# Normalising x on ScalarE, statistics one group earlier, and keys' parts on GpSimd in the projection stage

## The diff under test

Statistics of a group are taken one turn earlier (a fifth step `s`, group u+3; one more turn ahead). VectorE no longer normalises x: it makes rstd and shift = -mean * rstd, and ScalarE computes x * rstd + shift. On ScalarE the root comes right after the squares and values, then the normalisation, then sdev of the next group, then the queries' parts. The high parts of the keys go from ScalarE to GpSimd, which now works keys first and queries after them. On VectorE the statistics stand between the sum over squares and the reciprocal of the root.

```diff
@@ VectorE
-            def body(a, b, c, d):
+            def body(s, a, b, c, d):
                 if c:   # cosine and sine products
                 ...
                 if a:
                     g, odd = a
                     once(dve, normed, g)
+                    dve.wait_ge(sdev_made, g + 1)
+                    nc.vector.reciprocal(rstd, sdev).then_inc(rstd_made, 1)
+                    dve.wait_ge(rstd_made, g + 1)
+                    nc.vector.scalar_tensor_tensor(out=shift, in0=moments.rearrange("p (t k) -> p t k", k=2)[:, :, 0], scalar=-1.0,
+                                                   in1=rstd, op0=ALU.mult, op1=ALU.mult).then_inc(shift_made, 1)
+                if c:
+                    g, odd = c
+                    dve.wait_ge(turned, g + 1)
+                    once(dve, k_low, g)
+                    once(dve, q_low, g)
+                    ...            # the four products' sums: rotated
+                if b:
+                    g, odd = b
+                    dve.wait_ge(squared, 2 * g + 2)
+                    nc.vector.tensor_reduce(ssum, ...).then_inc(summed, 1)
+                if s:
+                    ...            # bn_stats, bn_aggr of group u+3: mom_made
-                if a:
-                    ...
-                    for j in range(GT):
-                        ins = nc.vector.tensor_scalar(xn[odd][:, j * P:(j + 1) * P], m.x[:, ds(g * GN + j * P, P)],
-                                                      moments[:, 2 * j:2 * j + 1], rstd[:, j:j + 1], ALU.subtract, ALU.mult)
-                    ins.then_inc(normed, 1)
                 if b:   # reciprocal of the root, normalised queries and keys
                 ...
@@ GpSimd
                 if c:
                     g, odd = c
+                    pool.wait_ge(rotated, g + 1)
+                    once(pool, qk_turned[QUADS - 1], g - 1)
+                    pool.sem_inc(k_go, 1)
+                    nc.gpsimd.tensor_copy(part[odd][1][:, :, 0::2], bcast(rot_h[1], 2, 2)).then_inc(k_high, 1)
+                    pool.wait_ge(k_high, g + 1)
+                    nc.gpsimd.tensor_tensor(part[odd][1][:, :, 1::2], ..., ALU.subtract).then_inc(k_low, 1)
                     pool.wait_ge(q_high, g + 1)
                     nc.gpsimd.tensor_tensor(part[odd][0][:, :, 2:4], ..., ALU.subtract).then_inc(q_low, 1)
-                    pool.wait_ge(k_high, g + 1)
-                    nc.gpsimd.tensor_tensor(part[odd][1][:, :, 1::2], ..., ALU.subtract).then_inc(k_low, 1)
@@ ScalarE
-                if a:   # sdev
                 if b:   # squares and values, two halves
+                if b:
+                    act.wait_ge(summed, g + 1)
+                    nc.scalar.activation(sroot, ssum, ACT.Sqrt, ...).then_inc(rooted, 1)
+                if a:
+                    act.wait_ge(shift_made, g + 1)
+                    once(act, xn_saved[odd], (g - odd) * 8)
+                    once(act, x_turned, g - 1)
+                    for j in range(GT):
+                        ins = nc.scalar.activation(xn[odd][:, j * P:(j + 1) * P], m.x[:, ds(g * GN + j * P, P)], ACT.Identity,
+                                                   bias=shift[:, j:j + 1], scale=rstd[:, j:j + 1])
+                    ins.then_inc(normed, 1)
+                if s:
+                    ...            # sdev of group u+3
                 if c:   # high parts of the queries
-                if b:   # root
-                if c:
-                    nc.scalar.activation(part[odd][1][:, :, 0::2], bcast(rot_h[1], 2, 2), ACT.Copy).then_inc(k_high, 1)
                 if d:   # two copies of turned parts, copy of turned x, two more
```

More of the change, by code:

```diff
@@ L112, in project_phase @@
         stats, moments = sb("stats", GT * 6), sb("moments", GT * 2)
-        sdev, rstd, pad = sb("sdev", GT), sb("rstd", GT), sb("pad", 1)
+        sdev, rstd, shift, pad = sb("sdev", GT), sb("rstd", GT), sb("shift", GT), sb("pad", 1)
         xn = [sb(f"xn{i}", GN) for i in range(2)]
@@ L146, in project_phase @@
         xn_saved = [sem(f"xn_saved{i}") for i in range(2)]
-        stat_made, mom_made, sdev_made, rstd_made = (sem(n) for n in ("stat_made", "mom_made", "sdev_made", "rstd_made"))
+        stat_made, mom_made, sdev_made, rstd_made, shift_made = (
+            sem(n) for n in ("stat_made", "mom_made", "sdev_made", "rstd_made", "shift_made"))
+        k_go = sem("k_go")
         squared = sem("squared")
@@ L174, in turn @@
             def turn(u, odd, inner=False):
-                body(*[(u + d, (odd + d) % 2) if inner or 0 <= u + d < GROUPS else None for d in (2, 1, 0, -1)])
-            for u in range(-2, 1):
+                body(*[(u + d, (odd + d) % 2) if inner or 0 <= u + d < GROUPS else None for d in (3, 2, 1, 0, -1)])
+            for u in range(-3, 1):
                 turn(u, u % 2)
@@ L204, in body @@
                     once(dve, normed, g)
+                    dve.wait_ge(sdev_made, g + 1)
[8 more added lines that the diff above has]
+                    once(dve, q_low, g)
+                    cs = qcos.rearrange("p (t w h s d) -> p t w h s d", t=GT, w=2, s=2, d=HD // 2)
+                    sn = qsin.rearrange("p (t w h s d) -> p t w h s d", t=GT, w=2, s=2, d=HD // 2)
+                    for w in range(2):
+                        r = rot[w].rearrange("p (t h s d) -> p t h s d", t=GT, s=2, d=HD // 2)
+                        nc.vector.tensor_tensor(r[:, :, :, 0], cs[:, :, w, :, 0], sn[:, :, w, :, 1], ALU.add)
+                        ins = nc.vector.tensor_tensor(r[:, :, :, 1], cs[:, :, w, :, 1], sn[:, :, w, :, 0], ALU.subtract)
+                    ins.then_inc(rotated, 1)
+                if b:
+                    g, odd = b
+                    dve.wait_ge(squared, 2 * g + 2)
+                    nc.vector.tensor_reduce(ssum, sq.rearrange("p (n d) -> p n d", d=HD), AX.X, ALU.add).then_inc(summed, 1)
+                if s:
+                    g, odd = s
                     if isinstance(g, int) and g < 2:
@@ L217, in body @@
                     ins.then_inc(mom_made, 1)
-                if c:
[L219 to L228, removed]
-                if a:
[L230 to L235, removed]
-                    for j in range(GT):
-                        ins = nc.vector.tensor_scalar(xn[odd][:, j * P:(j + 1) * P], m.x[:, ds(g * GN + j * P, P)],
-                                                      moments[:, 2 * j:2 * j + 1], rstd[:, j:j + 1], ALU.subtract, ALU.mult)
-                    ins.then_inc(normed, 1)
-                if b:
-                    g, odd = b
-                    dve.wait_ge(squared, 2 * g + 2)
-                    nc.vector.tensor_reduce(ssum, sq.rearrange("p (n d) -> p n d", d=HD), AX.X, ALU.add).then_inc(summed, 1)
                 if b:
@@ L328, in _, with body @@
         def _(pool):
-            def body(a, b, c, d):
+            def body(s, a, b, c, d):
                 if c:
                     g, odd = c
+                    pool.wait_ge(rotated, g + 1)
[3 more added lines that the diff above has]
+                    pool.wait_ge(k_high, g + 1)
+                    nc.gpsimd.tensor_tensor(part[odd][1][:, :, 1::2], bcast(rot_h[1], 2, 2), part[odd][1][:, :, 0::2],
+                                            ALU.subtract).then_inc(k_low, 1)
                     pool.wait_ge(q_high, g + 1)
@@ L334, in body @@
                                             ALU.subtract).then_inc(q_low, 1)
-                    pool.wait_ge(k_high, g + 1)
-                    nc.gpsimd.tensor_tensor(part[odd][1][:, :, 1::2], bcast(rot_h[1], 2, 2), part[odd][1][:, :, 0::2],
-                                            ALU.subtract).then_inc(k_low, 1)
             nc.gpsimd.memset(m.ident, 0.0).then_inc(const_made, 1)
@@ L379, in body @@
                                              ACT.Copy).then_inc(v_kept[h], 1)
+                if b:
+                    g, odd = b
+                    act.wait_ge(summed, g + 1)
+                    nc.scalar.activation(sroot, ssum, ACT.Sqrt, bias=m.eps_rms[:, 0:1], scale=1.0 / HD).then_inc(rooted, 1)
+                if a:
+                    g, odd = a
+                    act.wait_ge(shift_made, g + 1)
[6 more added lines that the diff above has]
+                if s:
+                    g, odd = s
+                    act.wait_ge(mom_made, g + 1)
+                    nc.scalar.activation(sdev, moments.rearrange("p (t k) -> p t k", k=2)[:, :, 1], ACT.Sqrt,
+                                         bias=m.eps_ln[:, 0:1]).then_inc(sdev_made, 1)
                 if c:
```

## The program it belongs to

```python
xn = _layernorm(x, axis=-1)                     # x: (4, 1024, 128); eps 1e-5
q = (xn @ Wq.T).reshape(B, T, 16, 8)            # 16 sub-heads of 8
k = (xn @ Wk.T).reshape(B, T, 16, 8)
v = (xn @ Wv.T).reshape(B, T, 8, 16)
q = apply_rotary(rmsnorm(q), cos, sin)
k = apply_rotary(rmsnorm(k), cos, sin)
# causal softmax attention in pairs of sub-heads, then x = x + s * g,
# then a linear attention with 8 experts (top 2) in layer 1
```

## Baseline

| what | value |
|---|---|
| profiled execution: time, span | 804.85 us, 803.1 us |
| busy: PE, DVE, ACT, POOL | 628.2, 553.0, 491.7, 357.1 us |
| projection stage, until the barrier | 0 to about 122 us |
| start of the cosine product (L199) in turns 2, 3, 4 | 62.20, 73.04, 83.88 us |
| busy from 60 to 90 us: PE, DVE, ACT, POOL | 20.91, 28.33, 22.89, 11.14 us |
| TensorE's granted clock from 60 to 90 us | 0.77 |
| ScalarE's root (L387), then keys' parts start | 0.40 us, 0.31 us after the root's start |
| two copies of turned parts (L359) in one row | 1.92 us |
| GpSimd's lower parts, queries and keys (L333, L336) | 2.12 us each |

### One profiled run, no edit

One profiled execution on the slowest core, in us unless ns is written; L12 is line 12 of the kernel. 1 busy time (PEld: TensorE's weight loads), 2 busy tenths in 40 slices (PEclk: granted clock), 3 DMA queues, 4 the chain that ended last, 5 costly groups with the idle time before them and its releaser, 6 DMA issues. The chain is left out here.

```text
span 803.1 us, 14052 instructions
## 1 busy us (share of the span) xinstructions
PE 628.2 (78%) x4241; PEld 323.5 (40%) x4242; DVE 553.0 (69%) x1372; ACT 491.7 (61%) x859; POOL 357.1 (44%) x512
## 2 busy tenths in 40 slices
PE   3647656999999999999999728877769877998820
PEld 1334441333333333333333315666546445655510
DVE  3999945779797979797977656575625444585734
ACT  2257775999999999999999523434334333444430
POOL 0233443444444444444443222227736776665643
PEclk9577875999999999999999957867879999999965
DMA  7000009910000000000000040012212222334241
GB/s 187 13 26 14 26 1 166 160 39 28 26 26 26 26 26 26 26 26 26 26 27 2 1 157 27 27 41 73 61 44 85 76 69 75 100 92 131 69 127 52
DMA packets 52993, 45.30 MB, mean 56 GB/s; under 512 B 5952, under 2 KB 47232, under 8 KB 52704
## 3 DMA queue, kind: packets, MB, share of 16 engines
q1 hardware_dynamic: 47232, 35.00, 17.2%
q0 software_dynamic: 4544, 9.35, 3.4%
q10 hardware_dynamic: 1184, 0.56, 0.3%
HBM read 15.72 MB, written 16.59 MB: 40 GB/s over the span
## 5 line engine op out<-in xcount | busy, mean ns | idle before, releaser
L699 ACT ACTIVATE attend_prob<-attend_ring 128x1024 f32<-128x1024 f32 (+1 forms) x320 | 280.1, 951 | 16.4 <-PE attend_ring L841 14.2
L646 POOL TENSOR_SCALAR_AFFINE_SELECT attend_prob<-attend_prob 128x256 f32<-128x256 f32 x256 | 117.3, 482 | 146.1 <-ACT attend_prob L699 145.5
L861 PE MATMUL attend_ps_o<-attend_prob,attend_v_slot 128*32 128x512 f32 (+3 forms) x1536 | 158.2, 500 | 0.0
L841 PE MATMUL attend_ring<-attend_qk_slot 32*128 32x512 f16 (+3 forms) x768 | 93.0, 335 | 16.0 <-ACT attend_prob L699 8.5
L1610 POOL DMA_INDIRECT expert_outputs<-expert_y_out,expert_goal_now x78 | 77.1, 989 | 52.3 <-POOL expert_goal_now L1605 20.3
L1796 PE MATMUL expert_ps_h<-w,expert_x_t 128*128 x156 | 89.5, 657 | 0.5 <-ACT expert_x_t L1730 0.5
L1743 ACT ACTIVATE expert_tanh<-expert_ps_h 128x256 f32<-128x256 f32 x78 | 30.0, 385 | 94.5 <-PE expert_ps_h L1796 94.5
L841 PEld LDWEIGHTS attend_ring<-attend_qk_slot 32*128 32x128 f16 x768 | 25.7, 91 | 130.9 <-ACT attend_prob L699 44.8
L929 POOL DMA_INDIRECT slots<-rows,slot_index x64 | 61.5, 962 | 34.1 <-issue 34.1
L1818 PE MATMUL expert_ps_y<-w,expert_hidden_t 128*128 x312 | 54.1, 298 | 13.5 <-DVE expert_y_out L1668 12.5
L1652 DVE SCALAR_TENSOR_TENSOR expert_silu<-expert_tanh,expert_ps_h 128x256 f32<-128x256 f32 x78 | 32.7, 419 | 42.8 <-ACT expert_tanh L1743 42.0
(11 more groups left out here) (232 smaller groups left out, 1215.2 us busy)
## 6 DMA issues: line engine op xcount, KB each, us to landing
attend_qk_slot<-qk_parts SPq DMA_DIRECT2D x16, 512.0 KB, 2.9
slots<-attend_zeros SPq DMA_DIRECT2D x26, 193.5 KB, 9.7
x_pairs<-slots SPq DMA_DIRECT2D x26, 193.5 KB, 2.6
expert_y_in<-expert_outputs SPq DMA_DIRECT2D x8, 512.0 KB, 6.9
xn_all<-project_xn SPq DMA_DIRECT2D x8, 256.0 KB, 2.3
w<-w_laid SPq DMA_DIRECT2D x1, 2048.0 KB, 7.8
rows<-rows SPq DMA_DIRECT2D x4, 512.0 KB, 3.6
out<-expert_result SPq DMA_DIRECT2D x8, 256.0 KB, 2.3
```

The source lines that it names most:

```text
L646: ins = nc.gpsimd.affine_select(out=edge, in_=edge, compare_op=ALU.is_ge, fill=0.0, base=0, pattern=[[0, 2], [1, P]], channel_multiplier=-1)
L699: nc.scalar.activation(probs(k, pair)[:, :, 0:width], scores[:, :, 0:width], ACT.Exp, scale=HD ** -0.5).then_inc(exp_made[u][pair], 1)
L841: ins = nc.tensor.matmul(dst[:, s * QC + at:s * QC + at + cols], qk_slot[slot][rows, T + j * P:T + (j + 1) * P], qk_slot[slot][rows, qc * ...
L861: ins = nc.tensor.matmul(ps_o[RB * s:RB * (s + 1), off:QC], v4[slot][:, j, s], probs(k, s // 2)[:, s % 2, at:at + cols], start=j == 0, sto ...
```

## A guess before measuring

Steady projection turns were to become bound by a chain through ScalarE and TensorE. First turns -2.0, last group -0.7 and four steady turns +2.4 gave near -0.3 us: 804.8 us, range 802.0 to 807.4.

## Timing with the edit

New time over old: 1.0036, so close to no change.

The changed kernel takes 808.2 us (median of 12 runs, 807.1 to 809.9) against 805.4 us before on the same chip: 1.0036 times as long, 95% interval 1.0025 to 1.0046, so 2.8 us slower. The forecast was 804.8 us with a range of 802.0 to 807.4.

A forecast was written before the change was run, and what follows sets the result against it.

The forecast's parts named there:

- VectorE is relieved and its turn falls from 10.84 to about 9.3 us: Projection stage: VectorE loses the 1.12 us normalisation and its wait, gains a shift of about 0.2 us; turn about 9.3 us.
- A second chain closes through ScalarE and TensorE: Projection turn, from one copy of turned x to the next: 12.0 us at the low clock, 10.9 us at the high.
- The normalisation costs 1.1 us: On ScalarE, between root and next copy of x: normalising x takes about 1.1 us, estimated from VectorE's 1.12.
- Four steady turns lose about 2.4 us: Projection stage: steady turns end 0 to 1.2 us longer; four of them, two at each clock, lose about 2.4 us.
- The fill and the first turns gain about 2 us: Turns 0 and 1, where VectorE alone sets the pace: about 2 us gained, including 1.1 us lost at the fill.
- The last group gains about 0.7 us: End of the projection stage: perhaps 0.7 us gained at the last group, whose rotation is held less by GpSimd.
- The strongest way to the other side: Projection stage: every turn runs at the low clock, the chain takes 12.0 us four times, and the kernel takes 807.5 us.
- Later stages are untouched: Stages after projection: the change leaves them as they were.

## Afterwards

### Why the prediction was wrong

The main cause of the measured loss of 2.8 us: the change moved the limit of a turn from VectorE to a loop through ScalarE and TensorE, and put the normalisation of x, 1.55 us, into that loop between the root and the next copy of turned x, where nothing covers it. Two runs show it. With only the order on ScalarE turned round, normalisation first and root after it, the kernel took 0.9988 times the time before (interval 0.9972 to 1.0004) instead of 1.0036. With only the normalisation back on VectorE it took 0.9998 (0.9982 to 1.0014). Both leave the earlier statistics and the keys' parts on GpSimd as they are, so those two parts of the change don't make the loss.

The prediction had this loop and failed in two terms of its sum. For the projection stage it added up to -0.3 us, and the stage took 3.9 us more. Of the 4.2 us between them 2.6 us lie in the four steady turns, 1.8 of these in the price of the normalisation, 1.5 us in the gain of the first turns, and 0.2 us in the last group. Term by term:

- *VectorE is relieved and its turn falls from 10.84 to about 9.3 us.* Right in direction, and the size did not matter. It works 10.4 us a turn after the change, because GpSimd's work, now later in the turn, holds the cosine product for 3.0 instead of 1.9 us; then it waits 1.0 to 2.1 us for the squares. Relief of an engine that then waits is worth nothing: with GpSimd's work in the loop cut by some 2 us a turn the cosine product fell from 3.00 to 1.23 us, the wait grew from 2.09 to 3.69 us, and the kernel took 809.6 us.

- *A second chain closes through ScalarE and TensorE and takes 12.0 us with matmuls at the low clock, 10.9 us at the high one.* Right in every link but one. The turn from 63.73 to 76.29 us adds up as 5.88 us to the second square, 0.63 to the sum, 1.25 for it, 0.31 from root to normalisation, 1.55 for that, 0.18 for sdev, 0.95 for the queries' parts and 1.81 for two copies: 12.56 us. The next one, with faster matmuls, took 11.40 us.

- *The normalisation costs 1.1 us.* This is the step that failed. The figure was taken over from VectorE, whose four instructions took 1.12 us, and ScalarE's take 1.64 us. Each of the four, 128 columns with a scale and a bias from memory, takes 0.48 us, and they follow each other at about 0.39 us; all 512 columns in one instruction took 0.81 us, and with that alone (all four tiles with the factor and shift of the first) the kernel took 802.0 us. The miss is 0.45 us a turn, 1.8 us in four turns, and it applies to the turn ahead of them too. A row of the profile before was nearer: ScalarE's root on 128 columns, with a bias from memory, took 0.40 us and the next instruction started 0.31 us after it, so four of them can be estimated at 1.33 us. By the Trainium skill (ScalarE: Activation LUTs, What ACT_TABLE_LOAD costs) an instruction costs 186 ns and 0.833 ns a column, each operand read per partition adds about 93 ns, and neighbours overlap by about 93 ns; by its figures one row of four is estimated at 1.64 us and one of 512 columns at 0.80 us. The traces agree, with 1.64 and 0.81 us.

- *Four steady turns lose about 2.4 us.* They lost 4.95 us (48.03 against 43.08 us between VectorE's sums over squares in turns 2 and 6). 1.8 us of the miss is the normalisation. Of the other 0.7 us, 0.3 us is that the four turns before took 43.08 and not four times 10.84 us; the rest is spread over other links and not split by a run.

- *The fill and the first turns gain about 2 us.* This is the second term that was mis-sized: only 0.5 us was left by turn 2 (its sum over squares started at 57.69 us, before at 58.22 us). The sum of turn 1 was 1.17 us ahead (46.20 against 47.37 us), although one of the roundings of weights took 3.22 instead of 2.10 us: its inputs are both in memory, and it ended 1.2 us after a GpSimd difference that now ran until 37.03 instead of 36.01 us. Then the longer loop took 11.49 instead of 10.85 us for the next turn.

- *The last group gains about 0.7 us.* Nearly right: from the last sum to the next stage it took 20.33 us instead of 20.87.

- *The strongest way to the other side, every turn with slow matmuls, 807.5 us.* The kernel took 808.2 us, but not in that way, and that the figures are near each other is chance: slow and fast matmuls alternated, the normalisation cost 0.45 us more in every turn, and the first turns gained less. The spread of the matmuls does count now. With them shortened by a third in the loop (values left out) three turns fell to 10.3 to 10.4 us and the kernel to 805.1 us. Before the change a 4.74 us row of matmuls passed inside VectorE's 10.84 us and cost only 0.4 us in the turn behind it, where GpSimd, delayed, held the cosine product for 2.42 instead of 1.88 us.

- *Later stages are untouched.* Nearly. The barrier of the stage came 3.9 us later in the profiled run, the first exponential of the attention 5.0 us later, since the first load of turned parts landed 4.1 instead of 3.0 us after its issue, and the second layer started 4.2 us later. The profiled runs as wholes differ by 3.8 us, the medians by 2.8 us. Why the load was slower was not tried, but it is not the order of work in the turn: it took 3.7 to 4.3 us in six of the eight profiles, also where the kernel was as fast as before or faster (3.9 us with normalisation ahead of the root, 3.7 us with it in one instruction), and 3.0 us before the change and with the normalisation back on VectorE. In each of the six a transfer on the queue of instructions (q14, one packet) fell between the load's issue and its landing, in the other two none. That they go together is all that is shown.

### What to carry to other kernels

When work is moved off the busiest engine, write down the next loop that closes over the turn, link by link, and price every moved piece by the receiving engine's own rows for that shape and operand form. Place the moved piece where the receiving engine waits anyhow: here, with the same 1.6 us a turn on ScalarE, the kernel took 808.2 us with it behind the root and 804.2 us with it in front. After such a move the spread of a formerly covered engine counts: of two neighbouring turns the one with 4.86 us of matmuls was 1.15 us longer than the one with 3.71 us.

### What the runs showed of the hardware

GpSimd and VectorE keep each other out for whole instructions when both read two tensors from memory, in the products and differences seen here. With GpSimd's difference running from 62.09 to 64.21 us the cosine product, issued at 62.29, ended 1.08 us after it. It works both ways: in turn 6 of the changed kernel the cosine product came first, GpSimd's difference took 2.98 instead of 2.12 us, and the sine product behind it 3.14 instead of 1.21 us. The sum over squares (one tensor read) kept its 1.2 us beside GpSimd's difference (70.24 to 71.46 us, inside 69.46 to 71.58 us). The Trainium skill (SBUF — State Buffer, Who interferes with whom) says so: a VectorE instruction with two inputs in SBUF contends with a GpSimd instruction that reads SBUF, and whichever starts first keeps the other out. The traces agree.

A shorter loop can gain twice: with the normalisation in one instruction TensorE's projections took 13.7 us in four turns instead of 16.9 us, with the same instructions, and the kernel gained 6 us where 4 were expected. The mean granted clock during the four rows was 0.74, 0.80, 0.84 and 0.89 of full, after the change 0.57, 0.75, 0.58 and 0.80. The length of a row times this clock is 2.8 us in all eight (4.86 x 0.57, 3.12 x 0.89), so the granted clock accounts for the whole spread of their lengths. What decides the clock was not isolated.
